# Attention scores in four row tiles of TensorE, one head each, and values three rounds behind

**Profiler page.** The page is one execution under the profiler, slowest core; times in us unless marked ns, Lnnn a source line. Parts: engine busy times, 40 slices in busy tenths (PEclk is TensorE's granted clock), DMA queues, the critical chain, the costliest instruction groups (busy, mean ns, idle before and its releaser), DMA issues.

```text
span 528.1 us, 8359 instructions
## 1 busy us (share of the span) xinstructions
PE 498.2 (94%) x3070; PEld 304.4 (58%) x3070; DVE 357.3 (68%) x460; ACT 348.4 (66%) x710; POOL 129.9 (25%) x124
## 2 busy tenths in 40 slices
PE   6998999999999999998999998899998899989997
PEld 5787888888975444443444543453543353536885
DVE  6476375274255768797768797768797768795554
ACT  3432342433308879897989996888996888995330
POOL 1560000020003231204232204331213331218440
PEclk9899999999999999999999999999999999998999
DMA  7890320410793576484666475756484333584552
GB/s 229 308 337 6 114 86 1 159 40 12 200 211 85 104 139 142 71 157 115 120 122 142 81 150 113 137 105 141 75 162 106 61 61 79 98 171 141 182 166 99
DMA packets 31641, 66.37 MB, mean 126 GB/s; under 512 B 3152, under 2 KB 10320, under 8 KB 29648
## 3 DMA queue, kind: packets, MB, share of 16 engines
q1 hardware_dynamic: 23536, 43.82, 29.1%
q0 software_dynamic: 8064, 22.02, 23.9%
HBM read 28.87 MB, written 14.94 MB: 83 GB/s over the span
## 4 chain that ended last, share of the span: by engine, by line
PE 62%; DVE 16%; ACT 12%; DMA 6%; issue 2%; SPq 0%; DVEq 0%; ACTq 0%
PE banks L800 14%; DVE acc L1093 12%; PE banks L818 11%; ACT prob L628 11%; PE banks L699 11%; PE banks L716 10%; PE banks L858 9%; DMA prob<-prob 5%; PE banks L834 2%; PE banks L669 2%; DMA g_all<-in_wq 1%; PE banks L685 1%; DVE meanvar L908 1%; PE banks L830 1%; DVE acc L1085 0%
## 5 line engine op out<-in xcount | busy, mean ns | idle before, releaser
L628 ACT ACTIVATE prob<-banks 128x512 f32<-128x512 f32 (+1 forms) x560 | 270.1, 741 | 38.6 <-PE banks L800 38.6
L1093 DVE TENSOR_TENSOR acc<-acc,prob 128x2048 f32<-128x2048 f32 (+2 forms) x92 | 169.1, 1838 | 10.9 <-ACT prob L628 0.5
L800 PE MATMUL banks<-q_stack,k_stack 98*128 98x512 f32 (+1 forms) x560 | 148.0, 404 | 0.1
L800 PEld LDWEIGHTS banks<-q_stack,k_stack 98*128 98x128 f32 x560 | 99.3, 188 | 75.5 <-ACT prob L628 39.1
L818 PE MATMUL banks<-prob,v_all 128*32 128x512 f32 (+3 forms) x1280 | 133.5, 534 | 1.5 <-ACT yT L635 1.4
L533 POOL TENSOR_SCALAR_AFFINE_SELECT prob<-prob 128x512 f32<-128x512 f32 x64 | 57.8, 917 | 191.5 <-ACT prob L628 191.0
L818 PEld LDWEIGHTS banks<-prob,v_all 128*32 128x32 f32 x1280 | 33.7, 109 | 65.8 <-ACT prob L628 35.7
L1093 DVE TENSOR_TENSOR acc<-prob 128x2048 f32<-128x2048 f32 (+1 forms) x16 | 34.8, 2178 | 37.4 <-ACT prob L628 37.4
L524 POOL DMA_DIRECT2D prob<-prob x24 | 25.9, 1077 | 77.9 <-ACT prob L628 71.3
L834 PE MATMUL banks<-acc,ones 128*32 128x512 f32 x128 | 18.0, 631 | 11.7 <-DVE acc L1093 11.1
L1100 DVE STREAM_TRANSPOSE sumT<-banks 128x512 f32<-128x512 f32 x16 | 11.5, 716 | 22.1 <-PE banks L834 22.1
(11 more groups left out here) (142 smaller groups left out, 602.3 us busy)
## 6 DMA issues: line engine op xcount, KB each, us to landing
q_stack<-q_scr SPq DMA_DIRECT2D x48, 256.0 KB
prob<-prob POOLq DMA_DIRECT2D x12, 1024.0 KB, 7.8
prob<-prob POOLq DMA_DIRECT2D x12, 768.0 KB, 7.2
x_re<-in_x SPq DMA_DIRECT2D x4, 1024.0 KB, 6.1
out<-o_st SPq DMA_DIRECT2D x16, 256.0 KB, 2.0
x_all<-in_x SPq DMA_DIRECT2D x3, 1024.0 KB, 16.5
k_stack<-k_scr SPq DMA_DIRECT2D x12, 256.0 KB, 7.0
x_all<-in_x SPq DMA_DIRECT2D x4, 256.0 KB, 3.7
```

Source lines behind the costliest of these rows:

```text
L628: a(p[:, g0:g1, c0:c0 + TB - first_q(k)], score_out(e), ACT.Exp, scale=SCALE).then_inc(S["exp_done"], 1)
L800: last = mm_(score_out(e), k_stack[h % 2][:, i * P:(i + 1) * P], q_stack[unit(k) % NQ][:, g0:g1, first_q(k):TB], start=True, stop=True)
L1093: v.tensor_tensor(to[:, :, q0:TB], before[:, :, q0:TB], p[:, :, c0:c0 + TB - q0], ALU.add).then_inc(S["added"], 1)
```

**Old kernel.**

| | us |
|---|---|
| time, median of 3 runs (lowest to highest) | 532.75 (527.63 to 532.85) |
| the profiled execution's own time | 529.84 |
| its span in the profile | 528.1 |
| TensorE matmuls busy | 498.2 (94%) |
| VectorE busy | 357.3 (68%) |
| ScalarE busy | 348.4 (66%) |
| GpSimd busy | 129.9 (25%) |

**Task.**

```python
def _L0_attn_ref(x, Wq, Wk, Wv, Wo):          # x: (1, 2048, 512), after a layer norm
    q = (x @ Wq).reshape(b, t, KV, G, D)      # KV = 4, G = 4, D = 32
    k = (x @ Wk).reshape(b, t, KV, D)
    v = (x @ Wv).reshape(b, t, KV, D)
    scores = jnp.einsum('bqhgd,bkhd->bhgqk', q, k) * scale
    scores = jnp.where(causal_mask, scores, -jnp.inf)
    w = jax.nn.softmax(scores, axis=-1)
    y = jnp.einsum('bhgqk,bkhd->bqhgd', w, v).reshape(b, t, H * D)
    return y @ Wo

x = L0_attn_x
xn = _layernorm(x, axis=-1)
s = _L0_attn_ref(xn, ...)
g = _silu(_L0_ffn_ref(xn, ...))               # linear + top-2 of 8 LoRA experts
return x + s * g
```

**Modification.** The stacked operand is given up. Keys are loaded four times, once for each group of 32 partitions, in a high and a low part; queries of head g lie on partitions 32g to 32g + 31. A round's scores are three passes, and in each pass four matmuls of 32 rows, one for each head, into four banks. `k_stack` holds three halves of 1024 keys, so a head's keys take 16 loads of 128 KB instead of 3 of 256 KB. The steps of a round write into the same four banks, and ScalarE takes two heads in one instruction where their banks are neighbours. Batches of two are replaced by one round of scores and then the values of the round three before (`LAG`). The unit of block 0 has one step summed on TensorE instead of VectorE, and the prob slots are held for longer. `y_bank` becomes bank 7. The out-of-range path gets its shift from a fourth pass.

```diff
-        ring = [bank[i] for i in (4, 5, 0, 1, 2, 3, 7)]
+        ring = [4, 5, 6, 0, 1, 2, 3]
-        y_bank = bank[6]
+        y_bank = bank[7]
-        k_stack = [sb(f"k_stack{s}", [KROWS, T], F32R, sbk) for s in range(2)]
-        q_stack = [sb(f"q_stack{n}", [KROWS, G, TB], F32R, sbk) for n in range(NQ)]
+        k_stack = sb("k_stack", [P, NK, 2, HALF], F32R, sbk)
+        q_stack = sb("q_stack", [P, NQ, 2, TB], F32R, sbk)
...
-        BATCH = 2
-        CHAIN = {1: (0, 5), 2: (0, 9, 3), 3: (0, 13, 3, 6)}
+        LAG = 3
+        SUMS = {0: "DDPD", 1: "CDDDDCDD", 2: "CDDCDDDDDCDD", 3: "CDDCDDCDDDDDDCDD"}
...
+        for b in range(N_ROUNDS + LAG):
+            if b < N_ROUNDS:
+                order_in_ring += [("head", (b, g)) for g in range(G)]
+            if b >= LAG and last_of_unit(rounds[b - LAG][-1]):
+                order_in_ring.append(("unit", unit(rounds[b - LAG][-1])))
...
+        for m in range(N_ROUNDS):
+            g = 0
+            while g < G:
+                b = in_ring["head", (m, g)]
+                two = 0 < g < G - 1 and in_ring["head", (m, g + 1)] == b + 1
...
+                events.append((m, g, g + 1 + two))
+                g += 1 + two
...
-            free_at[s] = max([m + 4] + [ends + 3 for k in ks if k in receivers] + [m + 7 for k in ks if k in merge_no])
+            free_at[s] = max([m + LAG + 3] + [m + 7 for k in ks if k in merge_no]
+                             + [ends + LAG + 2 for k in ks if k in receivers or k in on_pe[unit(k)]])
...
+            def load_k(h, half, loaded):
+
+                for g in range(G):
+                    for part in range(2):
+                        sp.dma_start(k_stack[g * D:(g + 1) * D, (2 * h + half) % NK, part, :].bitcast(F32),
+                                     k_scr[part, h, :, half * HALF:(half + 1) * HALF]).then_inc(loaded, 16)
...
# ScalarE
-                a(p[:, g0:g1, c0:c0 + TB - first_q(k)], score_out(e), ACT.Exp, scale=SCALE
+                c, b = first_col(m), in_ring["head", (m, g0)]
+                act.wait_ge(S["scored"], G * m + g1)
+                a(prob[slot_of[m]][:, g0:g1, c:TB], banks[:, b:b + g1 - g0, c:TB], ACT.Exp, scale=SCALE
...
# TensorE
+            def score(to, h, j, i, g, q0, n, q_slot, k_slot, start, stop):
+
+                s, m = PASSES[n]
+                rows, col = slice(g * D, (g + 1) * D), i * P % HALF
+                return mm_(to, k_stack[rows, k_slot, s, col:col + P], q_stack[rows, q_slot, m, q0:TB],
+                           start=start, stop=stop, skip_group_check=True)
...
-                last = mm_(score_out(e), k_stack[h % 2][:, i * P:(i + 1) * P], q_stack[unit(k) % NQ][:, g0:g1, first_q(k):TB],
-                           start=True, stop=True)
...
+                for n in range(3 + shifted):
+                    for g in range(G):
+                        if n == 0:
...
+                            ring_free("head", (m, g))
+                        to = bank[in_ring["head", (m, g)]]
+                        for k in ks:
...
+                                last = score(at, h, j, i, g, q0, n, (h * NB + j) % NQ, (2 * h + i * P // HALF) % NK,
+                                             begins, ends)
+                        if n == 2 + shifted:
+                            last.then_inc(S["scored"], 1)
...
+            def attend(shifted):
+
+                for b in range(N_ROUNDS + LAG):
+                    if b < N_ROUNDS:
+                        scores(b, shifted)
+                    if b >= LAG:
+                        for k in rounds[b - LAG]:
+                            values(k)
+                        if last_of_unit(rounds[b - LAG][-1]):
+                            end_sums(rounds[b - LAG][-1])
```

More of the change, by code:

```diff
@@ L151, in program @@
         causal = yT[:, 3, 0:TB + (TT - 1) * P]
-        shift_st = [q_stack[1 + n][0:1, :, :] for n in range(SHIFT)]
+        shift_st = [k_stack[0:1, 2, :, :].rearrange("p a t -> p (a t)").rearrange("p (g t) -> p g t", g=G),
+                    q_stack[0:1, 1:3, :, :].rearrange("p a b t -> p (a b) t")]
         sbk.close()
@@ L182, in program @@
         q_stored = [sem(f"q_stored{h}") for h in range(KV)]
-        k_loaded = [S["k_loaded0"], S["k_loaded1"]]
+        k_loaded = [sem(f"k_loaded{b}") for b in range(NK)]
         def order(j):
@@ L238, in program @@
-        NEV = len(events)
[L239 to L254, removed]
+            return prob[slot_of[round_of[k]]], (P if diag(k) == TT - 1 else first_q(k))
@@ new lines, in first_col @@
+        def first_col(m):
+            return P if len(rounds[m]) > 1 else first_q(rounds[m][0])
+        in_ring, before_in_ring, order_in_ring = {}, {}, []
+        for b in range(N_ROUNDS + LAG):
[3 more added lines that the diff above has]
+                order_in_ring.append(("unit", unit(rounds[b - LAG][-1])))
+        for n, use in enumerate(order_in_ring):
+            in_ring[use] = ring[n % NRING]
+            before_in_ring[use] = order_in_ring[n - NRING] if n >= NRING else None
@@ new lines, in program, with exps_to @@
+        events, event_of = [], {}
+        for m in range(N_ROUNDS):
[3 more added lines that the diff above has]
+                two = 0 < g < G - 1 and in_ring["head", (m, g + 1)] == b + 1
+                for n in range(g, g + 1 + two):
+                    event_of[m, n] = len(events)
+                events.append((m, g, g + 1 + two))
+                g += 1 + two
+        NEV = len(events)
+        def exps_to(k):
+            return event_of[round_of[k], G - 1] + 1
@@ L256, in program, with sum_bank @@
+        def sum_bank(u):
+            return bank[in_ring["unit", u]]
         masks, mm = [], 0
@@ L259, in program, with steps_with @@
             masks.append(mm)
-        def step_of(u, i):
-            return steps.index((u // NB, u % NB, i))
-        chains = {u: [step_of(u, i) for i in CHAIN[u % NB]] for u in range(KV * NB) if u % NB in CHAIN}
+        def steps_with(u, letter):
+            return [k for k in range(NS) if unit(k) == u and SUMS[u % NB][steps[k][2]] == letter]
+        chains = {u: steps_with(u, "C") for u in range(KV * NB) if steps_with(u, "C")}
+        on_pe = {u: steps_with(u, "P") for u in range(KV * NB)}
         receivers = [ks[0] for ks in chains.values()]
@@ L275, in program @@
         for u in range(KV * NB):
-            own = [k for k in range(NS) if unit(k) == u and k not in chains.get(u, ())]
+            own = [k for k in range(NS) if unit(k) == u and k not in chains.get(u, []) + on_pe[u]]
             if u % NB:
@@ L291, in program @@
             ends = max(n for n in range(N_ROUNDS) if unit(rounds[n][0]) == unit(ks[0]))
-            free_at[s] = max([m + 4] + [ends + 3 for k in ks if k in receivers] + [m + 7 for k in ks if k in merge_no])
[L295 to L310, removed]
+            free_at[s] = max([m + LAG + 3] + [m + 7 for k in ks if k in merge_no]
+                             + [ends + LAG + 2 for k in ks if k in receivers or k in on_pe[unit(k)]])
+        out_bank = [bank[b] for b in (0, 1, 2, 3, 4, 5, 6) if b != in_ring["unit", KV * NB - 1]][:4]
         range_steps = [(j, i) for j in range(NB) for i in range(TT * (j + 1))]
@@ L395, in _ @@
             with out_of_range(sp):
-                sp.wait_ge(k_loaded[0], 48)
+                for half in range(2):
+                    sp.wait_ge(k_loaded[half], 128)
                 for j in range(AHEAD):
-                    sp.wait_ge(q_loaded[j], 48)
+                    sp.wait_ge(q_loaded[j], 32)
                 with sp.Fori(0, KV) as h:
@@ L417, in _ @@
                         sp.sem_inc(S["passed"], 1)
-                load_k(0, S["range_loaded"])
+                for half in range(2):
+                    load_k(0, half, S["range_loaded"])
                 for j in range(AHEAD):
@@ L422, in scored_to @@
             def scored_to(h, j):
[L424 removed]
+                sp.wait_ge(S["scored"], G * (round_of[steps.index((h, j, order(j)[-1]))] + 1))
             for h in range(KV):
@@ L490, in _ @@
             pool.wait_ge(S["xn_ready"], NT)
-            for s in range(2):
-                pool.memset(k_stack[s][SUM_ROWS:KROWS, :].bitcast(F32), 1.0).then_inc(S["stacks_made"], 1)
-            pool.wait_ge(S["stacks_made"], 2)
+            pool.wait_ge(S["q_done"], KV * NB)
+            rows = rows_of[:, :, :]
+            pool.memset(rows, 1.0).then_inc(S["rows_picked"], 1)
+            pool.wait_ge(S["rows_picked"], 1)
+            pool.affine_select(out=rows, in_=rows, compare_op=ALU.is_ge, fill=0.0, base=0,
+                               pattern=[[-D, G], [-SHIFT, NB]], channel_multiplier=1).then_inc(S["rows_picked"], 1)
+            pool.wait_ge(S["rows_picked"], 2)
+            pool.affine_select(out=rows, in_=rows, compare_op=ALU.is_ge, fill=0.0, base=SHIFT - 1,
+                               pattern=[[D, G], [SHIFT, NB]], channel_multiplier=-1).then_inc(S["rows_picked"], 1)
+            pool.wait_ge(S["rows_picked"], 3)
+            for g in range(G):
```

(112 more changed lines are left out.)

92 lines of the change are left out of this document (43 added, 49 removed).

**Effect.** The edit saved 0.87% of the run time.

The changed kernel takes 526.41 us (median of 18 runs, 524.99 to 530.85) where the kernel before took 531.69 us beside it (18 runs). The ratio is 0.9913, 95% interval 0.9891 to 0.9936: 4.6 us faster by the ratio, where 21 us were forecast. That is under a quarter of the forecast gain, though the time itself lies inside the stated range of 495 to 534 us. The profiled execution took 526.42 us.

A forecast was written before the change was run, and what follows sets the result against it. The prediction took ScalarE's exponentials to bound attention, with TensorE close behind. Shared instructions 8 us plus idle time 16 us less key loads 3 us made 21 us off 532.75 us: 512 us, range 495 to 534 us.

The forecast's parts named there:

- Row tiles overlap like column tiles, three passes for about 0.8 us: TensorE's scores: if row tiles overlap as the values' four tiles do, three passes cost 0.8 us for 1.06 us.
- Alternating every round gives back about 0.15 us: TensorE: scores and values alternate every round, not every second, which gives back perhaps 0.15 us.
- A round stays near 1.88 us, set by ScalarE: Attention rounds: ScalarE's exponentials, not TensorE, keep a round near 1.88 us.
- 8 us were forecast: ScalarE's exponentials: three instructions a round instead of four, saving 8 us over 144 rounds.
- At the ends of units 16 us of ScalarE's idle time go: Ends of units: the 1.5 us wait for VectorE's adds goes, sums remain; idle time 23 us after 39.
- 23 us in all were forecast: ScalarE's idle time in attention: estimated at 23 us after the change, 39 us before.
- The small key loads cost 3 us at the start: Start of the kernel: the 16 small key loads may cost 3 us.
- The strongest way to the other side: TensorE's scores: row tiles overlap only in pairs, a round about 2.5 us, 613 us; slower by over 1%: 0.15.

**Why the prediction missed its size.**

The forecast was 21 us and the direction faster; measured were 4.6 us. The main cause of the shortfall: ScalarE has to wait for the transfers by which GpSimd's queue adds one step's exponentials to another's. With those transfers left out the kernel took 518.54 us, ratio 0.9755 where the changed kernel's was 0.9913, so they cost 8.4 us of the missing 16. In the kernel before they cost ScalarE nothing, and TensorE 5.3 us of waits before the sums at the ends of four units, which the change did away with. The kernel before was not run without its transfers, so what they cost it in time is not known.

Why ScalarE waits for them now is seen from three things. First, transfers of one unit go one after another, each 7.7 us in the median from issue to landing, before the change 7.5 us. Second, the slots that they read from (there are seven buffers for a round's exponentials) come back sooner. Counted from the kernels' own plan, a slot with such a step was used again 8 to 10 rounds later, and with values three rounds behind it is 6 or 7, as the other slots are held for longer and there are still seven. Third, a round is shorter: 1.90 us, so 7 rounds are 13.3 us, where 8 were over 15 us. With the new order and the old matmuls of 98 rows, whose slot plan is the same, a round takes 2.12 us and ScalarE waits 0.5 us for transfers instead of 9.5 us. So the plan alone did not do it; it took the plan together with faster rounds. Two things stay open there: the transfers also landed a little sooner in that kernel, 7.2 us in the median, and faster rounds with the old plan were not measured. GpSimd's timeline in one unit, before and after, with ScalarE's beside it after the change (start, duration), shows the chain:

```profile
215.41 1.29 POOL L524 DMA_DIRECT2D prob<-prob  x1
222.63 0.86 POOL L524 DMA_DIRECT2D prob<-prob  x1 [5.93 <-ACT prob L628]
230.15 0.85 POOL L524 DMA_DIRECT2D prob<-prob  x1 [6.67 <-ACT prob L628]
```

```profile
225.99 0.86 POOL L549 DMA_DIRECT2D prob<-prob  x1 [6.63 <-PE banks L868]
233.03 7.69 ACT L653 ACTIVATE prob<-banks 128x512 f32<-128x512 f32 x12 [0.59 <-DMA prob<-prob]
233.52 0.85 POOL L549 DMA_DIRECT2D prob<-prob  x1 [6.67 <-PE banks L868]
241.87 3.04 ACT L653 ACTIVATE prob<-banks 128x384 f32<-128x384 f32 x6 [1.16 <-DMA prob<-prob]
```

Transfers follow each other at 7.2 and 7.5 us before and at 7.9 and 7.5 us after (the unit's first was issued at 218.07 us); after the change ScalarE goes on only when one has landed.

Point by point:

- **Row tiles overlap like column tiles, three passes for about 0.8 us.** Right in kind, 0.90 us measured. A pass of four 32-row matmuls follows the last one after 0.23 us, as long as one 98-row matmul takes in the kernel before, so the overlap is nearly fourfold; the first and the last pass of a round take 0.34 us, beside the change to and from the values. The Trainium skill, "TensorE: Matmul & The Clock Gate", Part 3, gives 3.07 times for four tiles of 32 rows and 512 columns. Here the average over a round's scores, with the changes in it, comes to 0.23 / 0.075 = 3.1 times, and between two passes without a change it is about 4 times; for this kernel the trace decides.
- **Alternating every round gives back about 0.15 us.** Right: with the old matmuls a round went from about 1.95 us in pairs to 2.12 us one by one. The Trainium skill, "TensorEngine Tiling (Array Packing)", Key Properties, says that a change of tiling mode drains the engine; the longer round agrees with that, though no run here separates a drain from other costs of the switch. Row tiles then took 0.22 us off, 2.12 to 1.90 us: three passes for four 98-row matmuls.
- **A round stays near 1.88 us, set by ScalarE.** The length was right and the engine wrong. In the middle of a unit ScalarE begins a round's exponentials every 1.86 us (352.29, 354.15, 356.01 us) and TensorE a round every 1.90 us. Without the transfers TensorE was busy for 59.45 of 60 us and ScalarE for 55.04 us. So the 6.2 us of work that shared instructions took off ScalarE (8 us were forecast) could not all become time.
- **At the ends of units 16 us of ScalarE's idle time go.** This step failed. The wait for VectorE did go (11.1 to 1.9 us), but ScalarE's idle time rose from 38.6 to 43.4 us: 9.5 us are the waits for transfers, which the forecast didn't look for, although the diff changed how long slots are held. The other 33.7 us are waits for TensorE, where 23 us in all were forecast. Even without transfers ScalarE waited 33.3 us for TensorE in the kernel that also lacked the branch.
- **The small key loads cost 3 us at the start.** Something was lost there, but no run shows it lost to the loads: with the second half of the keys loaded after the queries the time was the same within the noise (527.82 us). The wait of 2.0 us goes with the branch over the out-of-range path in TensorE's code: without the branch it was gone. The kernel before has the branch too, over a third as many matmuls, and shows no such wait; that the length matters is only argued. The removal was worth about 2 us where the transfers were gone too (516.67 against 518.54 us, not clear of the noise). Where they were left in, the kernel without the branch took 530.52 us and so gained nothing.
- **The clock was not in the forecast.** With row tiles the granted clock fell to 0.50 to 0.52 of full speed in at least one stretch of 3 us at the start, with and without that wait; with the 98 rows, in the old order and the new, it stayed at 1.00 there. From the first scores to the first unit's copy out of its bank took 13.6 us with row tiles (neither branch nor transfers) and 10.6 us with 98 rows in the same order: 3 us. That the low clock alone makes them was not isolated.
- **The strongest way to the other side, row tiles that overlap only in pairs,** did not come true. A worse one lay nearby: row tiles in the old order took 559.41 us, ratio 1.0517, since a round's four banks are complete only together. The new order is what makes row tiles usable, and it costs 2.5 us by itself (ratio 1.0051).

The sum: 4.6 us measured, 8.4 us for the transfers and about 2 us for the wait at the branch (the least certain of the three) make 15 us, which is what the kernel without both gained (0.9717). Of the remaining 6 us, 3 are the slower start. The last 3 were not isolated: rounds of 1.90 us for 1.88 us would make 144 x 0.02 = 2.9 us, and TensorE's full timeline at the ends of units is the other candidate.

**What to carry to other kernels.**

When a change holds buffers for longer or makes the rounds that count their lives shorter, look for everybody else who must be done with them, slow transfers off the critical path above all: their slack is in microseconds, the plan's in rounds. A matmul split in passes over several banks finishes those banks together, so the ring of banks and the order of work have to be changed with it. And before taking work off an engine, check which of two near-equal limits will be left.

**What was not expected of the hardware.**

- In every kernel with row tiles TensorE's clock fell at the start of the attention, although it was busy: 2.47 of 3 us from 160 to 163 us, then 0.62, 0.50 and 0.74 in the next three stretches of 3 us (the kernel with neither branch nor transfers). The kernels with 98 rows stayed at 1.00 in the same place with the same rounds.
- A wait of 4.03 us of ScalarE for one transfer, which left TensorE idle for 3.76 us, was followed by a stretch at 0.50. So a late transfer can cost more than its wait. The kernel before shows it too: 0.53 of full speed from 476 to 478 us, after TensorE waited 2.74 us for a transfer.
- A jump in TensorE's instructions over a long stretch that isn't executed (480 matmuls or more) went with 1.7 to 3.5 us in which the engine did nothing. Over the 160 matmuls of the kernel before there was no such gap, and without the branch none either.
